# One bank and one exponential per head, and a fourth ring bank, in a causal attention layer

### Which function is being tuned?

```python
qkv = jnp.einsum('bsd,de->bse', layernorm(x), W_exp) + b_exp
scores = jnp.einsum('bhqd,bhkd->bhqk', q, k) * jax.lax.rsqrt(jnp.float32(hd))
scores = scores * mask - 10000000000.0 * (1.0 - mask)      # causal
attn = jax.nn.softmax(scores, axis=-1)
ctx = jnp.einsum('bhqk,bhkd->bhqd', attn, v)
x = x + (jnp.einsum('bsd,de->bse', ctx, W_comp) + b_comp)
h = silu(einsum('bsd,hd->bsh', layernorm(x), w_gate/127)) * einsum('bsd,hd->bsh', layernorm(x), w_up/127)
x = x + einsum('bsh,dh->bsd', h, w_down/127)
```

### What was edited?

Each head's scores now have one PSUM bank, a wait and an exponential of their own; three such banks are used in turn. The bank that this leaves joins the ring for the maxima in the attention (in the projection the ring stays at three); a helper maps an event's number to its bank and to how often the bank was used before. TensorE's order in a step becomes: two heads' scores, one ring fill, the third head, the weighing, the fourth head, the remaining ring fills. GpSimd and the weighing wait for the exponential of the last head that they read. What is computed, and with which operands, is as before.

```diff
-RING = 3
-SLOTS = 2
+FEED_RING, RING = 3, 4
+SLOTS = 3
...
+    def where(self, start):
+
+
+        ahead = sum(len(group) for step in first_events() for group in step)
+        if start < ahead:
+            return start % FEED_RING, start // FEED_RING
+        cycle = [FEED_RING] + [(ahead + i) % FEED_RING for i in range(FEED_RING)]
+        bank = cycle[(start - ahead) % RING]
+        return bank, (start - ahead) // RING + len(range(bank, ahead, FEED_RING)) * (bank < FEED_RING)
...
+    def room(self, eng, start):
+
+        bank, uses = self.where(start)
+        if uses:
+            eng.wait_ge(self.ring_free[bank], uses)
...
-        if start >= RING:
-            self.emptied(pe, start - RING)
+        bank = self.bank(start)
+        self.room(pe, start)
...
-        score_ps = [ctx.enter_context(nc.psum_tensor(f"score_ps{p}", [P, 2, CH], F32)) for p in range(SLOTS)]
+        score_ps = banks(nc, ctx, "score_ps", SLOTS)
...
+        def head(s, j, h):
+
+            return (s * JU + j) * UH + h
...
-                            pool.wait_ge(probs_done, s * (PAIRS * JU) + (n + 1 + SC))
+                            pool.wait_ge(probs_done, head(s, j, 2 * pair + 1) + 1)
...
-                    for pair in range(PAIRS):
-                        n = PAIRS * j + pair
-                        act.wait_ge(scores_full, s * (PAIRS * JU) + (n + 1))
-                        if pair == 0:
+                    for h in range(UH):
+                        m = head(s, j, h)
+                        act.wait_ge(scores_full, m + 1)
+                        if h == 0:
                             act.wait_ge(pv_done, s * JU + (j + 1))
-                        act.activation(probs[:, n % PRING, :, lo:CH], score_ps[pair][:, :, lo:CH], ACT.Exp,
+                        act.activation(probs[:, (PAIRS * j + h // 2) % PRING, h % 2, lo:CH], score_ps[m % SLOTS][:, lo:CH], ACT.Exp,
                                        scale=SCALE).then_inc(probs_done, 1)
...
-            def scores(s, b, c, jj, pair):
-
-                n = PAIRS * (before[c] + jj) + pair
+            def scores(s, b, c, jj, h):
+
+                m = head(s, before[c] + jj, h)
                 lo = P * max(0, jj - CT * c)
-                pe.wait_ge(probs_done, s * (PAIRS * JU) + (n - PAIRS + 1 + SC))
-                for e in range(2):
-                    mm = pe.matmul(score_ps[pair][:, e, lo:CH], ops[b].k(2 * pair + e, ROWSM, slice(jj * P, (jj + 1) * P)),
-                                   ops[b].q(2 * pair + e, ROWSM, slice(c * CH + lo, (c + 1) * CH)), start=True, stop=True)
-                mm.then_inc(scores_full, 1)
+                if m >= SLOTS:
+                    pe.wait_ge(probs_done, m - SLOTS + 1)
+                pe.matmul(score_ps[m % SLOTS][:, lo:CH], ops[b].k(h, ROWSM, slice(jj * P, (jj + 1) * P)),
+                          ops[b].q(h, ROWSM, slice(c * CH + lo, (c + 1) * CH)), start=True, stop=True).then_inc(scores_full, 1)
...
                 if diag >= 0:
-
                     pe.wait_ge(probs_masked, u * (QC * NDIAG) + (NDIAG * c + PAIRS * (diag + 1)))
-                else:
-
-                    pe.wait_ge(probs_done, u * (PAIRS * JU) + (PAIRS * (j + 1) + SC))
+                pe.wait_ge(probs_done, head(u, j, UH - 1) + 1)
...
-                    fills(now[0:1])
                     scores(s, b, c, jj, 0)
                     scores(s, b, c, jj, 1)
-                    fills(now[1:3])
+                    fills(now[0:1])
+                    scores(s, b, c, jj, 2)
                     if len(pending) > LAG:
                         weigh(*pending.pop(0))
-                    fills(now[3:])
+                    scores(s, b, c, jj, 3)
+                    fills(now[1:])
```

More of the change, by code:

```diff
@@ L161, in __init__ @@
     def __init__(self, nc, ctx, consts):
-        self.ring = banks(nc, ctx, "ring", RING)
+        self.ring = banks(nc, ctx, "ring", FEED_RING)
         self.part_max = sbuf(nc, ctx, "part_max", [P, 2, UH, CT, QC])
@@ L172, in __init__, with bank, free @@
         self.consts = consts
-    def emptied(self, eng, start):
-        eng.wait_ge(self.ring_free[start % RING], start // RING + 1)
+    def where(self, start):
[5 more added lines that the diff above has]
+        return bank, (start - ahead) // RING + len(range(bank, ahead, FEED_RING)) * (bank < FEED_RING)
+    def bank(self, start):
+        return self.ring[self.where(start)[0]]
+    def free(self, start):
+        return self.ring_free[self.where(start)[0]]
+    def emptied(self, eng, start):
+        bank, uses = self.where(start)
+        eng.wait_ge(self.ring_free[bank], uses + 1)
+    def room(self, eng, start):
+        bank, uses = self.where(start)
+        if uses:
+            eng.wait_ge(self.ring_free[bank], uses)
     def fill(self, pe, ops, u, event, start):
         kind, c = event[0], event[1]
-        bank = self.ring[start % RING]
-        if start >= RING:
-            self.emptied(pe, start - RING)
+        bank = self.bank(start)
+        self.room(pe, start)
         if kind == "scores":
@@ L205, in take @@
                 if x == c:
-                    read = dve.tensor_tensor_reduce(self.unread[:, start % RING, here], bank[:, here], self.consts.mask[:, CH - n:CH],
+                    read = dve.tensor_tensor_reduce(self.unread[:, self.where(start)[0], here], bank[:, here], self.consts.mask[:, CH - n:CH],
                                                     1.0, NEG, ALU.add, ALU.max, to)
@@ L209, in take @@
                     read = dve.tensor_reduce(to, bank[:, here], AX.X, ALU.max)
-            read.then_inc(self.ring_free[start % RING], 1)
+            read.then_inc(self.free(start), 1)
             if (t, heads[-1], x) == (CT - 1, UH - 1, c):
@@ L226, in take @@
                 dve.wait_ge(self.max_loaded[c % 2], u * 128 + 64 * (c // 2))
-            dve.tensor_copy(self.max_rows[:, c % 2, :], bank[0:2 * UH * CT, 0:P]).then_inc(self.ring_free[start % RING], 1)
+            dve.tensor_copy(self.max_rows[:, c % 2, :], bank[0:2 * UH * CT, 0:P]).then_inc(self.free(start), 1)
     def place(self, sp, ops, c, start):
@@ L620, in attend @@
         probs = sbuf(nc, ctx, "probs", [P, PRING, 2, CH])
-        ring, ring_full, ring_free, emptied = maxima.ring, maxima.ring_full, maxima.ring_free, maxima.emptied
+        maxima.ring += banks(nc, ctx, "ring_more", RING - FEED_RING)
+        ring_full, ring_free, ring_bank, emptied = maxima.ring_full, maxima.free, maxima.bank, maxima.emptied
         max_loaded, max_rows = maxima.max_loaded, maxima.max_rows
@@ L643, in attend @@
         last_events = len(in_order(ring_events(False, True)))
-        assert step_len % RING == 0 and len(in_order(ring_events(True, False))) == step_len - 1
+        assert len(in_order(ring_events(True, False))) == step_len - 1
         NDIAG = CT * PAIRS
@@ L649, in attend @@
         LAG = 2
-        SC, PC = PAIRS, PRING // PAIRS
+        PC = PRING // PAIRS
+        def head(s, j, h):
+            return (s * JU + j) * UH + h
         def ring_start(s):
@@ L779, in _ @@
         def _(act):
-            act.sem_inc(probs_done, SC)
             act.sem_inc(out_copied, FREE)
@@ L790, in take_max_rows @@
                     act.wait_ge(max_loaded[c % 2], u * 128 + 64 * (c // 2))
-                act.activation(max_rows[:, c % 2, :], ring[start % RING][0:2 * UH * CT, 0:P], ACT.Copy).then_inc(ring_free[start % RING], 1)
+                act.activation(max_rows[:, c % 2, :], ring_bank(start)[0:2 * UH * CT, 0:P], ACT.Copy).then_inc(ring_free(start), 1)
             def take_ctx(u, c, start):
@@ L796, in take_ctx @@
                     act.wait_ge(ctx_ready, u * QC + (c - 1))
-                act.activation(ctx_raw[:, c % 2].rearrange("p n w -> p (n w)"), ring[start % RING][:], ACT.Copy
-                               ).then_inc(ring_free[start % RING], 1)
+                act.activation(ctx_raw[:, c % 2].rearrange("p n w -> p (n w)"), ring_bank(start)[:], ACT.Copy
+                               ).then_inc(ring_free(start), 1)
             def take(u, event, start):
@@ L833, in take @@
                 kind, c = event[0], event[1]
-                bank = ring[start % RING]
+                bank = ring_bank(start)
                 if kind == "scores":
@@ L850, in take @@
                     dve.wait_ge(turned_hi, (KD if kind == "x_turn" else 0) + c + 1)
-                    dve.tensor_tensor(lo[:, c, :], bank[:], hi[:, c, :].bitcast(F32), ALU.subtract).then_inc(ring_free[start % RING], 1)
+                    dve.tensor_tensor(lo[:, c, :], bank[:], hi[:, c, :].bitcast(F32), ALU.subtract).then_inc(ring_free(start), 1)
                 elif kind == "project":
                     dve.wait_ge(front.xb_done, 1)
-                    dve.tensor_tensor(front.x1[:, c, :], bank[:, 0:D], front.xb[:, c, :], ALU.add).then_inc(ring_free[start % RING], 1)
+                    dve.tensor_tensor(front.x1[:, c, :], bank[:, 0:D], front.xb[:, c, :], ALU.add).then_inc(ring_free(start), 1)
```

(2 more changed lines are left out.)

### Where does the old version spend its time?

One profiled execution on the slowest core, in us unless ns is written; L12 is line 12 of the kernel. 1 busy time (PEld: TensorE's weight loads), 2 busy tenths in 40 slices (PEclk: granted clock), 3 DMA queues, 4 the chain that ended last, 5 costly groups with the idle time before them and its releaser, 6 DMA issues. The chain is left out here.

```text
span 1172.1 us, 19801 instructions
## 1 busy us (share of the span) xinstructions
PE 1116.0 (95%) x7290; PEld 635.0 (54%) x7290; DVE 905.6 (77%) x2276; ACT 714.9 (61%) x949; POOL 335.1 (29%) x425
## 2 busy tenths in 40 slices
PE   5999999999999999999999999999999799999998
PEld 4766644444444444444444444444443388888887
DVE  5688898998899899888899989889983055555553
ACT  4544377777767777786776777678677533222332
POOL 3865242142133213214213321421433311111100
PEclk9999999999999999999999999999999899999999
DMA  5898333034005105201500510342001011111101
GB/s 187 251 283 254 127 69 69 6 61 81 7 17 104 27 2 95 47 6 38 105 7 2 109 38 1 66 76 56 7 10 42 19 44 52 54 54 48 45 18 36
DMA packets 135776, 76.80 MB, mean 66 GB/s; under 512 B 91136, under 2 KB 114688, under 8 KB 135680
## 3 DMA queue, kind: packets, MB, share of 16 engines
q1 hardware_dynamic: 135680, 75.53, 26.0%
HBM read 45.62 MB, written 29.36 MB: 64 GB/s over the span
## 5 line engine op out<-in xcount | busy, mean ns | idle before, releaser
L817 ACT ACTIVATE probs<-score_ps 128x1024 f32<-128x1024 f32 (+3 forms) x640 | 537.2, 894 | 173.0 <-PE score_ps L911 167.7
L209 DVE TENSOR_REDUCE part_max<-ring 128x1 f32<-128x512 f32 x768 | 484.4, 684 | 46.0 <-PE ring L188 41.0
L188 PE MATMUL ring<-qk_sb 48*128 48x512 f32 (+3 forms) x1280 | 401.2, 431 | 18.8 <-DVE part_max L209 6.4
L188 PEld LDWEIGHTS ring<-qk_sb 48*128 48x128 f32 x1280 | 193.1, 184 | 308.5 <-DVE part_max L209 153.4
L931 PE MATMUL out_ps<-probs,v_sb 128*32 128x512 f32 (+3 forms) x2560 | 303.0, 546 | 0.0
L911 PE MATMUL score_ps<-qk_sb 50*128 50x512 f32 (+3 forms) x1280 | 252.0, 392 | 4.0 <-ACT probs L817 3.4
L206 DVE CUSTOM_DVE_ANT_0 unread<-ring,mask 128x384 bf16<-128x384 f32 (+3 forms) x512 | 225.8, 486 | 37.3 <-PE ring L188 36.4
L755 POOL TENSOR_SCALAR_AFFINE_SELECT probs<-probs 128x256 f32<-128x256 f32 x256 | 102.8, 408 | 374.9 <-ACT probs L817 372.1
L911 PEld LDWEIGHTS score_ps<-qk_sb 50*128 50x128 f32 x1280 | 140.3, 186 | 50.1 <-ACT probs L817 42.5
L733 POOL TENSOR_TENSOR inv_sum<-ctx_raw,minus_one 128x16 f32<-128x16 f32 x32 | 93.0, 2906 | 175.3 <-ACT ctx_raw L797 175.3
L1122 ACT ACTIVATE silu<-g_ps 128x512 f32<-128x512 f32 x48 | 28.7, 598 | 123.7 <-PE u_ps L1247 123.7
(11 more groups left out here) (121 smaller groups left out, 1106.4 us busy)
## 6 DMA issues: line engine op xcount, KB each, us to landing
qk_sb<-qk_scratch SPq DMA_DIRECT2D x384, 64.0 KB, 2.5
qk_scratch<-qk_sb SPq DMA_DIRECT2D x32, 512.0 KB, 5.4
xt<-in_L_attn_x SPq DMA_DIRECT2D x8, 512.0 KB, 5.9
v_scratch<-v_sb SPq DMA_DIRECT2D x8, 512.0 KB, 5.3
v_sb<-v_scratch SPq DMA_DIRECT2D x32, 128.0 KB, 3.6
ctx_scratch<-ctx_out SPq DMA_DIRECT2D x32, 128.0 KB, 2.0
xr<-in_L_attn_x SPq DMA_DIRECT2D x8, 512.0 KB, 5.1
ctx_now<-ctx_scratch SPq DMA_DIRECT2D x8, 512.0 KB, 4.1
```

Source lines behind the costliest of these rows:

```text
L188: mm = pe.matmul(bank[:, e * n:(e + 1) * n], ops.q(h, ROWS, slice(q_at, q_at + P)), ops.k(h, ROWS, slice(x * CH, x * CH + n)), start=(e == ...
L209: read = dve.tensor_reduce(to, bank[:, here], AX.X, ALU.max)
L817: act.activation(probs[:, n % PRING, :, lo:CH], score_ps[pair][:, :, lo:CH], ACT.Exp, scale=SCALE).then_inc(probs_done, 1)
```

### How long did it take before?

| What | us |
|---|---|
| median of three runs | 1177.27 (1175.45 to 1180.35) |
| the profiled execution's own time, and its span | 1174.09, 1172.1 |
| TensorE busy | 1116.0 (95%) |
| VectorE busy | 905.6 (77%) |
| ScalarE busy | 714.9 (61%) |
| GpSimd busy | 335.1 (29%) |

### What happened to the run time?

Run time went up by 4.8%.

The kernel became slower: 1.048 times the time before, 95% interval 1.044 to 1.052. The median of all four executions, 1266.86 us (before 1177.95 in the same series), lies between two pairs: the ratio takes the faster pair (1230.71 and 1237.85 us, mean granted clock 0.976 and 0.965), as in the other (1295.87 and 1301.69 us, 0.906 and 0.904) TensorE ran more of the time at its lower clock. The profiled execution took 1230.71 us with a span of 1228.8, 56.7 more than the span before.

A forecast was written before the change was run, and what follows sets the result against it. The prediction took VectorE, busy 90.49 of 100 us, as the engine nearest its limit, with ScalarE's added 75 us off the critical path. Some 40 percent of VectorE's 75 us idle would return: 1177 - 30 = 1147 us, between 1118 and 1180.

The forecast's parts named there:

- VectorE is nearest its limit, and its idle time ends with ring matmuls: In the attention's units: VectorE busy 90.49 of 100 us; most of its idle time, some 75 us, ends with ring matmuls.
- The fourth ring bank acts on this wait: VectorE's wait for ring matmuls: TensorE may run four tiles ahead; some 40 percent of VectorE's 75 us expected back.
- Two heads cost 75 us more of ScalarE, off the critical path: ScalarE's exponentials: two heads cost 0.12 us more than a pair, 640 times; full step 2.17 us, still under 2.46.
- The third score bank lets TensorE fill two heads ahead, about the stock of before in time: TensorE's score matmuls: three single banks would keep about the earlier stock of ready scores; no separate time was given.
- The way to the slower side: Score matmuls wait for single exponentials, the fourth behind the weighing: step 2.46 to 2.54 us, 26 us, 1203 us; slower 0.18.

### Why was the prediction wrong?

The prediction said 1147 us (1118 to 1180), faster with a chance of 0.70; the kernel took 1230.71 and 1237.85 us in its faster executions, 1.048 times as long. The main cause is a closed loop that three single score banks make with the weighing. In TensorE's order the weighing stands between the third and the fourth head's scores, and with three banks the third head's bank is freed by the fourth head's exponential of the step before. So exponential and bank (0.65 us from start to start), score (0.42), weighing (0.99) and score (0.54) follow each other in a ring of 2.60 us, and nothing in it overlaps. In the last unit, where the ring for the maxima has next to nothing to do, a step takes 2.60 us in the changed kernel, 2.07 in the kernel before, and 2.10 with a fourth score bank in the changed kernel's order. With half of the fourth head's exponential left out, steps that wait for no ring fill take 2.39 us; with half of the second head's left out they stay at 2.60.

Step by step:

- VectorE is nearest its limit, and its idle time ends with ring matmuls: right as a reading, but busy 90 of 100 us did not mean that VectorE set the pace by itself. In the kernel before, a full-width step took 2.07 us in the last unit, with almost no fills, and 2.50 on average in a unit at full clock (2.46 over all steps, the narrower ones included), so the ring was the slower part; that it was a loop of fill, reduction, next fill and weighing is read from the trace and was not tried by itself.
- The fourth ring bank acts on this wait: right. TensorE's loads for ring fills stood 308.5 us before and 57.9 after. With the ring put back to three in the changed kernel it took 1815.62 us, most of the attention at half clock. But VectorE did not get the time: it fell to 86 of 100 us busy, as the fills now come at the pace of the scores.
- Two heads cost 75 us more of ScalarE, off the critical path: near in size and half right in place. The exponentials' busy time rose by 60.9 us (537.2 to 598.1), and in the kernel before, with each pair's exponential split and nothing else, a unit at full clock took 98.6 us against 98.2. That kernel took 1191.73 us, ratio 1.013, the rest by more half-clock time. But of the four exponentials of a step the fourth head's is a link of the loop, and only the sum of the work was off the path.
- "The third score bank lets TensorE fill two heads ahead, about the stock of before in time": this is the step that failed. TensorE's loads for scores stood 50.1 us before and 322.5 after. What counts is not the stock of scores that lie ready but what stands in the round that a bank closes: here an exponential, a score, the weighing and a score in each step, 2.60 us. I compared 4 x 0.54 = 2.17 us of ScalarE in a full-width step with 2.46 us, a mean that holds narrower steps too, and never walked the round bank, weighing, bank.
- The way to the slower side was named with the right mechanism, the fourth head behind the weighing, but priced at 2.54 us a step and 1203 us as an assumption, not from the rows. Mean durations from the trace of the kernel before give an estimate: exponential 0.54, score 0.42, weighing 1.06, score 0.42, together 2.44 us. That is short of the 2.60 measured, but as long as the 2.46 us that a step took, and not the 2.17 us that I reckoned with.
- TensorE's clock was not in the sum. A unit at granted clock 1.00 went from 98.2 to 102.2 us, 32 us over eight units, and the last unit, which had run ahead before, lost more. Time at half clock in the attention, added up from slices of 2.5 us as 2 x (1 - granted clock) x length, grew from 14 to 48 us. A step at half clock took 4.07 us against 2.60, so 34 us more of it cost, as an estimate, about 34 x (1 - 2.60/4.07) = 12 of the 54.6 us that the attention grew by; the loop accounts for most of the rest.

The Trainium skill, "Perfetto Trace Analysis", section "Optimization Strategy", says that the same gap repeating on an engine that should be saturated can mean that there is not enough SBUF or PSUM for the next tile. The trace agrees: ScalarE's gap of 0.54 us came back every step in the last unit, and with a fourth score bank the step fell from 2.60 to 2.10 us and ScalarE was busy 8.32 of 8.40 us. The Trainium skill, "TensorE: Matmul & The Clock Gate", section "A second HAM failure mode: psum-queue depth-cycling", tells of a kernel whose cycling through PSUM banks left TensorE small idle times between its matmul groups, with a clock that swings between its two levels. The runs here fit that in part: with a matmul added that keeps TensorE busy (100.00 of 100 us) six units in a row ran at granted clock 1.00, at 115.1 to 115.2 us each; but the changed kernel, too, went through units with its small idle times at 1.00 throughout, at 102.2 us.

### What carries over to other kernels?

Before a bank is moved from one rotation to another, walk the round of each rotation through the engines' fixed orders: which reader frees the bank, what stands in TensorE's list between that fill and the next one, and how many steps one round spans; the sum of the times from start to start along the round, for each step, is a floor that no free bank elsewhere lowers. Here three single score banks in place of two pairs, with a 1.06 us weighing in the round, set a floor of 2.60 us for a full-width step, above the 2.50 us that such steps had taken on average, so relieving the ring brought nothing. No run here took the weighing out of the round by moving it behind the fourth head; what that would give is open. A stretch in which one of the rotations is empty, like the last unit here, shows the other's pace by itself.

### What did the hardware show that was not expected?

In some runs the granted clock weighed more than the schedule. With three score and three ring banks the granted clock was 0.50 from 400 to 500 us, and in most of the attention, and the kernel took 1815.62 us; at that clock TensorE's modelled share was 98.52 of 100 us, so the share alone does not show that a stretch is slow. Leaving out half of one exponential a step, outside the loop, left the units at full clock at 102.2 to 102.3 us but the kernel at 1272.27 us, with a mean granted clock of 0.93 against 0.976 in the changed kernel's profiled execution: less work, more time at 1.2 GHz. What lowers the clock in one unit and not in the next the runs do not tell.
